# Constants of a decoder layer packed into two arrays, each engine with its own first wait

## What was changed

The constants are laid out side by side in two arrays in DRAM: `first_pack` (identity, Wq Wk Wv, their biases, bo; 1024 columns) and `second_pack` (the other ones; 1122 columns). The bias rows are repeated over the partitions in the array. m_col is loaded first by itself. The order in the queue is m_col, x of group 0, first pack, x of group 1, second pack. TensorE and GpSimd wait for the first pack, ScalarE for m_col, and VectorE for m_col's chain; VectorE does what needs the second pack after its first step of stage 1. The memset of `vals` covers only the column that must be one. The rows of ones in `kst` and the fill of `sorted_in` come from arrays in DRAM, no longer from memsets and copies of GpSimd. One semaphore count of ScalarE in stage 2 (`qf`) is left out.

```diff
+    FIRST_PACK = (("ident", P), ("wqkv", 3 * D), ("bqkv", 3 * D), ("bo", D))
+    SECOND_PACK = (("headmask", P), ("wo", D), ("fcb", D), ("signs", 2 * P), ("map_w", 2 * P), ("map_b", 1), ("signcol", 1),
+                   ("before", P), ("expert_no", EXPERTS), ("tile_no", TILES), ("token_no", B))
...
         def sp_phase0(sp):
+            sp.dma_start(m_col[:], t["m_col"]).then_inc(s["scale_in"], 16)
             sp.dma_start(xs[:, 0:JP], x_seq(0)).then_inc(x_in[0], 16)
-            for dst, name in CONSTS:
-                sp.dma_start(ap_of(dst), t[name]).then_inc(s["const_in"], 16)
-            for dst, name in ROWS_BCAST:
-                sp.dma_start(dst, t[name].rearrange("(o f) -> o f", o=1).broadcast_to([P, D])).then_inc(s["const_in"], 16)
+            sp.dma_start(first_pack[:], t["first_pack"]).then_inc(s["const_in"], 16)
+            sp.dma_start(seqs(xs, 1), x_seq(1)).then_inc(x_in[1], 16)
+            sp.dma_start(second_pack[:], t["second_pack"]).then_inc(s["const2_in"], 16)
...
         def dve_phase0(v):
             v.memset(eps[:], LN_EPS)
             v.memset(ones_b[:], 1.0)
-            v.memset(vals[:], 1.0).then_inc(s["set"], 1)
-            v.wait_ge(s["const_in"], N_CONST)
-            v.tensor_copy(ident_b[:], ident[:]).then_inc(s["cast"], 1)
...
+            v.memset(vals[:, :, :, EX:EX + 1], 1.0).then_inc(s["set"], 1)
             v.wait_ge(s["esc"], 1)
...
+        def dve_constants(v):
+            v.wait_ge(s["const_in"], 16)
+            v.tensor_copy(ident_b[:], ident[:])
+            v.wait_ge(s["const2_in"], 16)
+            v.tensor_copy(before[:], before_f[:])
+            v.tensor_copy(map_b[:, 0:1], packed["map_b"])
+            v.tensor_tensor(map_w[:], map_w[:], signs[:], ALU.mult).then_inc(s["map_ready"], 1)
+            v.tensor_tensor(map_b[:, 1:2], packed["map_b"], signcol[:], ALU.mult).then_inc(s["map_ready"], 1)
+            v.wait_ge(s["inv_ready"], 1)
+
         def act_phase0(a):
-            a.wait_ge(s["const_in"], N_CONST)
+            a.wait_ge(s["scale_in"], 16)
...
             for i in range(-3, 0):
                 at(0, i)
+                if i == -3 and after_first is not None:
+                    after_first(eng)
...
-            v.wait_ge(s["inv_ready"], 1)
-            loop1(v, step)
+            loop1(v, step, dve_constants)
...
-            p.wait_ge(s["const_in"], N_CONST)
+            p.wait_ge(s["const_in"], 16)
...
-            pe.wait_ge(s["const_in"], N_CONST)
+            pe.wait_ge(s["const_in"], 16)
...
+        def ones(sp, k):
+            sp.dma_start(kst[k][ROWS:SHIFT_ROWS].rearrange("r h k -> r (h k)").bitcast(I32), t["ones"]).then_inc(s["ones_in"], 16)
...
         def sp_fill(sp):
-            sp.wait_ge(s["fill_set"], 2)
-            sp.dma_start(sorted_in.rearrange("(p j) r -> p j r", p=P), fill[:]).then_inc(s["filled"], 16)
+            sp.dma_start(sorted_in.rearrange("(p j) r -> p j r", p=P), t["fill"]).then_inc(s["filled"], 16)
...
+            for k in range(2):
+                ones(sp, k)
 
         def pool_fill(p):
             p.memset(eps_p[:], 0.0)
-            p.memset(fill[:], 0.0).then_inc(s["fill_set"], 1)
-            p.wait_ge(s["const_in"], N_CONST)
-            p.wait_ge(s["fill_set"], 1)
-            p.tensor_copy(fill[:, :, D:D + 1].bitcast(I32).rearrange("p j o -> p (j o)"), slot_no[:]).then_inc(s["fill_set"], 1)
             p.memset(mpart[:], 0.0).then_inc(s["ones_rows"], 1)
-            for k in range(2):
-                p.wait_ge(s["ones_rows"], k + 1)
-                p.memset(kst[k][ROWS:SHIFT_ROWS], 1.0).then_inc(s["ones_rows"], 1)
```

More of the change, by code:

```diff
@@ L86, in decoder_layer @@
         routed = nc.dram_tensor("routed", (TOK + SLOTS, D), F32).ap()
-        ident = sb("ident_s", [P, P])
+        first_pack = sb("first_pack", [P, sum(n for _, n in FIRST_PACK)])
+        second_pack = sb("second_pack", [P, sum(n for _, n in SECOND_PACK)])
+        packed = {}
+        for tile, fields in ((first_pack, FIRST_PACK), (second_pack, SECOND_PACK)):
+            at = 0
+            for n, width in fields:
+                packed[n] = tile[:, at:at + width]
+                at += width
+        ident, wqkv, bqkv, bo = (packed[n] for n in ("ident", "wqkv", "bqkv", "bo"))
+        headmask, wo, fcb, signcol, before_f = (packed[n] for n in ("headmask", "wo", "fcb", "signcol", "before"))
+        expert_no, tile_no = packed["expert_no"], packed["tile_no"]
+        token_no = packed["token_no"].bitcast(I32)
+        signs, map_w = (packed[n].rearrange("p (k f) -> p k f", k=2) for n in ("signs", "map_w"))
         ident_b = sb("ident_b", [P, P], BF16)
[L91 to L94, removed]
         before = sb("before_b", [P, P], BF16)
         ones_b = sb("ones_b", [P, P], BF16)
[L97 to L104, removed]
         m_col = sb("m_col", [P, 1])
         inv_scale = sb("inv_scale", [P, 4])
-        map_w = sb("map_w", [P, 2, P])
         map_b = sb("map_b", [P, 2])
         fcw = sb("fcw", [P, 2, D])
-        fcb = sb("fcb", [P, D])
         rw = sb("rw", [P, EXPERTS])
@@ L130, in decoder_layer @@
         s = {}
-        for n in ("const_in", "weights_in", "fill_set", "filled", "cast", "map_ready", "esc", "esc_dve",
+        for n in ("const_in", "weights_in", "filled", "scale_in", "map_ready", "esc", "esc_dve",
                   "inv_ready", "stat1", "mean1", "std1", "rstd1", "bias1", "xn1", "xT1p", "xT1", "qkvp", "qkv1",
                   "sq1", "ss1", "nrm1", "nmax1", "rn1", "qkn1", "qTp", "qT1", "kvp", "mt1", "mwp", "mw1", "yp",
[1 row of a table removed]
[1 row of a table added]
                   "qres", "qmid", "qlo", "ctxTp", "ctxT", "zkp", "kf", "khi", "kres", "kmid", "klo", "vp", "v_ready",
@@ L163, in wait_on_copy @@
             v.tensor_copy(carrier[:], eps[:])
[L168 to L174, removed]
         LATE = [(fcw, "fc_wT"), (rw, "router_wT"), (sg, "shared_gateT"), (su, "shared_upT"), (sd, "shared_downT")]
-        def ap_of(a):
-            return a if isinstance(a, bass.AP) else a[:]
         def sp_phase0(sp):
+            sp.dma_start(m_col[:], t["m_col"]).then_inc(s["scale_in"], 16)
             sp.dma_start(xs[:, 0:JP], x_seq(0)).then_inc(x_in[0], 16)
-            for dst, name in CONSTS:
-                sp.dma_start(ap_of(dst), t[name]).then_inc(s["const_in"], 16)
-            for dst, name in ROWS_BCAST:
-                sp.dma_start(dst, t[name].rearrange("(o f) -> o f", o=1).broadcast_to([P, D])).then_inc(s["const_in"], 16)
-        N_CONST = 16 * (len(CONSTS) + len(ROWS_BCAST))
+            sp.dma_start(first_pack[:], t["first_pack"]).then_inc(s["const_in"], 16)
+            sp.dma_start(seqs(xs, 1), x_seq(1)).then_inc(x_in[1], 16)
+            sp.dma_start(second_pack[:], t["second_pack"]).then_inc(s["const2_in"], 16)
         def dve_phase0(v):
@@ L190, in dve_phase0 @@
             v.memset(ones_b[:], 1.0)
-            v.memset(vals[:], 1.0).then_inc(s["set"], 1)
-            v.wait_ge(s["const_in"], N_CONST)
-            v.tensor_copy(ident_b[:], ident[:]).then_inc(s["cast"], 1)
-            v.tensor_copy(before[:], before_f[:]).then_inc(s["cast"], 1)
-            v.tensor_tensor(map_w[:], map_w[:], signs[:], ALU.mult).then_inc(s["map_ready"], 1)
-            v.tensor_tensor(map_b[:, 1:2], map_b[:, 0:1], signcol[:], ALU.mult).then_inc(s["map_ready"], 1)
+            v.memset(vals[:, :, :, EX:EX + 1], 1.0).then_inc(s["set"], 1)
             v.wait_ge(s["esc"], 1)
@@ L237, in sp_phase1 @@
         def sp_phase1(sp):
-            sp.dma_start(seqs(xs, 1), x_seq(1)).then_inc(x_in[1], 16)
             with sp.Fori(1, NG // 2) as g2:
@@ L243, in sp_phase1, with loop1 @@
                     sp.dma_start(seqs(xs, g2 * 2 + par), x_seq(g2 * 2 + par)).then_inc(x_in[par], 16)
-        def loop1(eng, step):
+        def loop1(eng, step, after_first=None):
             def group(g2, k):
@@ L542, in features @@
                     a.wait_ge(s[lo], g * 2 + (hf - 3))
-                a.activation(f, z, ACT.Exp, bias=map_b[:, hf:hf + 1]).then_inc(s[f_done], 1)
+                i = a.activation(f, z, ACT.Exp, bias=map_b[:, hf:hf + 1])
+                if f_done is not None:
+                    i.then_inc(s[f_done], 1)
                 if not (isinstance(g, int) and g < 2):
@@ L555, in body @@
                     features(g, par, g2, hf, bank[3 + hf][:], qf[par][hf], qpart[par][hf],
-                             "zqp", "qf", "qhi", "qlo", q_sent[par][hf])
+                             "zqp", None, "qhi", "qlo", q_sent[par][hf])
                 a.wait_ge(s["vp"], g + 1)
@@ L644, in sp_phase3 @@
                     sp.wait_ge(s["vp"], NG)
-                    sp.wait_ge(s["ones_rows"], 3)
+                    sp.wait_ge(s["ones_in"], 32)
                     for k in range(2, NBUF):
-                        sp.dma_start(kst[k][ROWS:SHIFT_ROWS], kst[0][ROWS:SHIFT_ROWS]).then_inc(s["ones_in"], 16)
+                        ones(sp, k)
                 sp.wait_ge(s["mT"], g + 1)
@@ L692, in shifted @@
```

(55 more changed lines are left out.)

## The computation

```
x = x + attn(layernorm(x))            # linear attention, 16 heads of 8, l2-normed q and k,
                                      # sim / 128**sigmoid(m), no softmax
x = x + xattn(ctx, ctx, layernorm(x)) # features exp(z), exp(-z) of z = head @ fm_w.T + fm_b,
                                      # softmax over 77 keys, fc
x = x + ffn(layernorm(x))             # shared SwiGLU of 512 + top-1 of 16 experts of 128,
                                      # scaled by the sigmoid of the router's logit
```

## Baseline

| | before |
|---|---|
| median of 3 runs | 536.94 us (532.17 to 540.25) |
| the profiled execution: its time / span | 532.83 us / 530.8 us |
| mean granted TensorE clock | 0.926 |
| busy: PE / DVE / ACT / POOL | 79% / 58% / 50% / 41% |
| first TensorE matmul starts | 23.21 us |
| DMA: packets, moved | 52996, 62.16 MB |
| granted clock in 0 to 119 / 119 to 210 / 210 to 530.8 us | 0.99 and more / 0.78 / 0.94 |
| GB/s moved in 0 to 23.2 / 23.2 to 34.8 us | 116 / 342 |
| PE busy in 210 to 530.8 us | 273.31 us |

### Its profile

One profiled execution on the slowest core, in us unless ns is written; L12 is line 12 of the kernel. 1 busy time (PEld: TensorE's weight loads), 2 busy tenths in 40 slices (PEclk: granted clock), 3 DMA queues, 4 the chain that ended last, 5 costly groups with the idle time before them and its releaser, 6 DMA issues.

```text
span 530.8 us, 11018 instructions
## 1 busy us (share of the span) xinstructions
PE 420.3 (79%) x3787; PEld 308.9 (58%) x3788; DVE 309.2 (58%) x890; ACT 266.9 (50%) x610; POOL 219.8 (41%) x292
## 2 busy tenths in 40 slices
PE   0178888876877668998998999869899987999940
PEld 0146656654544436888887888623556656777730
DVE  5377878752366665777778775384753332444433
ACT  0436556444877633676776777636552212343310
POOL 4732222320577644555555000030027752666650
PEclk9999999998788767999999999969899997999985
DMA  4780000000389995676775000000023114787729
GB/s 93 176 312 1 1 0 0 2 0 0 111 227 271 281 310 137 165 194 178 192 177 151 7 5 6 1 1 1 0 76 111 52 52 109 194 267 236 229 61 297
DMA packets 52996, 62.16 MB, mean 117 GB/s; under 512 B 8366, under 2 KB 49614, under 8 KB 51278
## 3 DMA queue, kind: packets, MB, share of 16 engines
q1 hardware_dynamic: 41172, 37.86, 24.9%
q0 software_dynamic: 4864, 20.43, 13.8%
q10 hardware_dynamic: 6912, 3.25, 2.5%
HBM read 40.34 MB, written 20.73 MB: 115 GB/s over the span
## 4 chain that ended last, share of the span: by engine, by line
PE 50%; DVE 15%; issue 9%; ACT 9%; POOL 6%; DMA 6%; SPq 3%; ACTq 1%; DVEq 0%; POOLq 0%
PE bank L710 6%; POOL sorted_in L1192 6%; PE bank L699 5%; PE bank L1282 3%; PE bank L416 3%; PE bank L672 3%; PE bank L395 3%; PE bank L734 2%; DVE mx L777 2%; PE bank L1283 2%; PE bank L524 2%; DMA kparts<-kpart 2%; PE bank L440 2%; PE bank L1212 2%; PE bank L403 1%
## 5 line engine op out<-in xcount | busy, mean ns | idle before, releaser
L849 ACT ACTIVATE prob<-bank 77x512 f32<-77x512 f32 x128 | 74.3, 595 | 22.8 <-PE bank L699 22.6
L777 DVE TENSOR_REDUCE mx<-bank 128x5 f32<-128x385 f32 (+1 forms) x96 | 55.3, 580 | 19.4 <-PE bank L672 16.5
L1197 POOL DMA_INDIRECT routed<-t_y,t_no x48 | 46.4, 967 | 32.6 <-DVE t_y L1066 26.7
L699 PE MATMUL bank<-qst,kst 99*77 99x128 bf16 x512 | 50.2, 221 | 1.0 <-DMA qst<-mT 0.7
L1192 POOL DMA_INDIRECT sorted_in<-h_rows,pos_s x32 | 31.1, 971 | 41.6 <-issue 41.6
L383 POOL TENSOR_TENSOR qkv<-qkv,rn 128x256 f32<-128x256 f32 x32 | 19.1, 627 | 63.7 <-DVE rn L301 63.7
L699 PEld LDWEIGHTS bank<-qst,kst 99*77 99x77 bf16 x512 | 38.4, 116 | 8.7 <-ACT prob L849 4.3
L672 PE MATMUL bank<-kst,qst 96*128 96x77 bf16 x512 | 35.4, 205 | 6.2 <-DVE mx L777 4.0
L1059 DVE TENSOR_TENSOR t_act<-bank,t_sg 128x128 f32<-128x128 f32 x48 | 14.0, 291 | 41.8 <-ACT t_sg L1151 41.8
L1147 ACT COPY t_hT<-bank 128x128 f32<-128x128 f32 x48 | 12.7, 265 | 49.6 <-PE bank L1273 43.8
L637 POOL DMA_DIRECT2D qst<-qparts x36 | 18.2, 505 | 46.4 <-DMA kst<-kparts 31.8
(11 more groups left out here) (178 smaller groups left out, 1068.0 us busy)
## 6 DMA issues: line engine op xcount, KB each, us to landing
qst<-qparts POOLq DMA_DIRECT2D x36, 256.0 KB, 3.5
t_w<-in_expert_w SPq DMA_DIRECT2D x48, 192.0 KB
qparts<-qpart SPq DMA_DIRECT2D x16, 384.0 KB, 7.4
kst<-kparts POOLq DMA_DIRECT2D x36, 154.0 KB, 3.8
kparts<-kpart SPq DMA_DIRECT2D x16, 231.0 KB, 7.7
sorted_in<-fill SPq DMA_DIRECT2D x1, 3168.0 KB, 10.3
t_row<-sorted_in ACTq DMA_DIRECT2D x48, 66.0 KB
qst<-qparts SPq DMA_DIRECT2D x12, 256.0 KB, 6.5
```

The lines of the kernel that those rows point to most:

```text
L699: i = pe.matmul(bank[2 + n % 2][0:KEYS, c * S:(c + 1) * S], kst[r][0:SHIFT_ROWS, h, t * KEYS:(t + 1) * KEYS], qst[r][0:SHIFT_ROWS, h, t * ...
L777: v.tensor_reduce(mx[:, b % JA, h0:h1], bank[n % 2][:, 0:(h1 - h0) * KEYS].rearrange("p (h k) -> p h k", k=KEYS), AX.X, ALU.max, negate=Tr ...
L849: a.activation(prob[n % PROBS][:].rearrange("p c t -> p (c t)"), bank[2 + n % 2][0:KEYS], ACT.Exp, scale=SCORE_SCALE).then_inc(s["expd"], 1)
L1197: p.indirect_dma_start(out=routed, out_offset=bass.IndirectOffsetOnAxis(ap=t_no[r][:].bitcast(U32), axis=0), in_=t_y[r][:], in_offset=None ...
```

## On the chip

The kernel after takes 518.98 us (median of 4 runs, 517.77 to 522.97) against 534.56 us (median of 4 runs of the kernel before). These two medians lie 15.6 us apart.

A forecast was written before the change was run, and what follows sets the result against it. The prediction took the start to be bound by one wait for all 21 constants, the last landing at 16.6 us. Statistics 13.1 us earlier gave 536.9 - 13.1 = 523.8 us, predicted as 524 us, range 518 to 530 us.

The forecast's parts named there:

- The kernel's start is bound by one wait: Kernel start: all 21 constants count on one semaphore, so no engine moves until the last lands at 16.6 us.
- Statistics 13.1 us earlier, near 4.9 us: Start of group 0: x lands near 4.5 us, statistics start near 4.9 us in place of 17.96, 13.1 us earlier.
- The second array lands at 10 us: Between groups 0 and 1: VectorE's 561 KB array lands at 8 to 16 us, taken as 10; group 1 at 11.3.
- The upper bound: Second array's landing: 1.6 MB at the early queue rate of 116 GB/s takes 14 us, so it lands at 16 us.
- The first eight projections take 4.78 us: TensorE, before the first bias add: eight projections take 4.78 us, putting that add near 13.6 us.
- GpSimd's memsets disappear, but TensorE doesn't wait for them: GpSimd set-up: the 8.46 us memset of kst and assembly of fill disappear, but TensorE doesn't wait for them.
- The rest moves forward as a whole: After the start: a chain of dependent steps, not of transfers, so all of it moves forward with the 13.1 us.
- The way to the other side: Last 320 us: granted clock falls from 0.94 to 0.89, 15 us more, time 539 us; slower was given 0.03.

## Afterwards

### Why the prediction was right, and where it was off

The main cause, outright: before the change VectorE, ScalarE, GpSimd and TensorE all waited for the last of 21 constants, which landed at 16.6 us; now VectorE starts on x alone, which is in 2.83 us after its issue, so the statistics start at 4.06 us in place of 17.96 and stage 1's first product `mt` at 24.24 us in place of 37.47. That 13.23 us lies inside the measured gain of 14.0 us (11.3 to 16.7).

Three parts of the change were tried by putting them back one at a time. With one wait for everything the first `mt` was 6.97 us later and the kernel took 525.05 us; with the full memset of vals, 6.21 us later and 524.37 us; with 18 small transfers in place of the two packs, the waits still separate, only 1.36 us later and 518.50 us. So the separate waits and the smaller memset are both needed for the gain: the waits let VectorE start on x, and the memset would otherwise hold it until 10.1 us. Once both are there, the packing, which gives the change its name, adds little. These sizes can't be added up, for with either the common wait or the full memset in place about half of the gain is gone. The other half isn't the separate waits' own: with packs, their order, the small memset and still one wait for everything, 6.26 us of the 13.23 remain, as the last constant then lands at 9.1 us in place of 16.6. (Of the 6.97 us that this run lost, about 0.9 is an estimate for a table load of ScalarE that slid behind the added waits; it ran ahead of the single wait in the kernel before.)

Point by point:

- *The kernel's start is bound by one wait.* Right, as above. Behind that wait stood a second bound, the memset of vals until 10.1 us; the prediction named the memset only as something that shrinks, and didn't say that nearly half of the gain would be lost without it.
- *Statistics 13.1 us earlier, near 4.9 us.* The mechanism was right, the size 0.8 us short: x was to be issued at 1.3 us, to take 3.2 us and to be used 0.4 us later; it was issued at 1.20, took 2.83, and the statistics followed at once, at 4.06.
- *The second array lands at 10 us, in a range of 8 to 16, and VectorE is back in time for the first bias add at 13.6 us; at 16 us some 5 us of the gain would go back.* It was in at 9.4 us, VectorE reached group 1 at 11.05 and the bias add came at 13.04. The upper bound, from the 116 GB/s of the small pieces before, was too dark: even with 18 small pieces the last was in at 12.26 us, and the squares of group 0 still began 0.31 us sooner than with two packs, since the projections before them took 4.77 us in place of 5.46. What that figure had in it was the rate of issue, one transfer in 0.475 us, and broadcasts that took up to 5.8 us, not what the queue can carry.
- *The first eight projections take 4.78 us.* This step failed. They took 5.46 us here and gave 0.66 us back. In six traces the same eight took 4.48 to 5.50 us, where the next group's took 2.85 in all but one. TensorE had done nothing before its first transposes in any of them. The column of the granted clock reads 1.00 in that stretch, but durations speak for the lower level, 1.2 GHz, over most of it: in the run with 18 small transfers the next two sets of eight took 4.51 and 4.70 us where the column reads 0.63 and 0.60. So the 4.78 us was itself one sample of a time that differs by up to 1 us between these traces, and it was taken as fixed. The Trainium skill ("TensorE: Matmul & The Clock Gate", section "Part 1") says that the throttled state is the default and activity releases it; the eight projections at 5.46 us and the next eight at 2.85 agree with that.
- *GpSimd's memsets disappear, but TensorE doesn't wait for them.* Nearly: with them put back the stretch from the squares to the first `mt` took 0.87 us more in the trace, within the noise of the time (519.48 us). The fill from DRAM took 14.8 us in place of 10.3, and nothing waited for it.
- *The rest moves forward as a whole.* Right: stage 2 started 13.0 us earlier. The profiled executions differ by only 9.7 us at the end, since the one of the kernel after is its longest run and took 65.9 us over stage 2, where five other traces, four of them of kernels that differ from it almost only in their start, took 61.6 to 64.2.
- *The way to the other side, a granted clock that falls from 0.94 to 0.89 in the last stages.* It didn't come: 0.95 in that stretch, and 0.928 over the whole against 0.926.

### What to carry to other kernels

At the start of a kernel, list for each engine the first input that it truly needs, queue the transfers in that order and give each its own semaphore: that, together with a smaller set-up on VectorE, was the gain here, and it came nearly as well with 18 small plain loads (11.87 of 13.23 us at the first `mt`). Where one common wait has to stay, shorten what it waits for: two packs under one wait still brought 6.26 us. Before pricing it, look at what each engine does while it waits, for the set-up that a wait hid (here a memset that ended at 10.1 us) becomes the next bound and takes half of the gain. Here the start-up gain moved through the dependent chain nearly whole (13.23 us at the first `mt`, 13.0 at stage 2), so judge it by an early event in the traces, and don't read the spans of two single executions whose later stages vary by 4 us.

### What the runs showed of the hardware

- A cast of VectorE beside an add of GpSimd is stretched. `before_b` took 1.23 us in the kernel after, from 9.44 to 10.67, while GpSimd's add of 1.25 us ran from 9.32 to 10.57, and 0.23 us with 18 small transfers, where no such add ran beside it. With GpSimd's memsets put back it happened again: the step on nrm took 1.12 us (18.91 to 20.03) beside an add that ended near 19.9, and 0.23 us in the kernel after. The Trainium skill ("SBUF — State Buffer", section "SBUF: two separate sides") tells of a port pair that VectorE and GpSimd hold in turn for a whole instruction; the 1.23 and 1.12 us agree. The stretched cast stayed off the chain of the kernel after.
- The memset of `vals` shows as 7.31 us after 1.76 us of "issue". From the end of the instruction before it (1.04 us) to its own end (10.11) are 9.07 us; in the chain with the full memset put back it is this whole stretch that counts. The Trainium skill ("VectorE: DVE Perf Modes", section "Zero memsets can be issued as uint32 (trn2)") says one cycle for each element, and its table of specifications 0.96 GHz: an estimate of 9.07 us for 8704 elements, which agrees with the whole and not with the 7.31. The small memset of 512 elements doesn't settle it: the same count gives an estimate of 0.53 us, where it shows 0.48 us after 0.42 us of "issue", 0.90 us as a whole.
- Small transfers cost issue slots, not much time each: of the 18, those of 64 KB landed 2.2 to 2.4 us after issue (median), and the last one 1.9 us after its own, while the queue issued one in 0.475 us.
- A table load of ScalarE can run ahead of the wait of the instruction that needs it, or behind. With one wait ahead of the first exponential the load of 1.28 us began at 0.76 us, long before the wait was over at 16.6; with three waits in a row there it began at 9.12 us, behind the one for the second pack.
